# Two score pairs back to back, casting transfers issued earlier, small copies for the up stack, and mask tables computed on the chip

### What does this kernel compute?

```python
# attention over a paged cache; 8 query heads (H), 4 key heads (G), 64 wide, T = 256, D = 512
q, k, v = x @ Wq.T, x @ Wk.T, x @ Wv.T
q, k = _rope(_rms(q, q_norm_scale), pos), _rope(_rms(k, k_norm_scale), pos)   # pos = kv_lens + t
# rows k, v are written into pages, the last writer wins; the pages are gathered again
allowed = (kpos <= pos) & (kpos > pos - 256)
p = softmax(where(allowed, q @ k_all.T * SCALE, -inf))
a = (p @ v_all) @ Wo.T
# feed-forward, 2048 hidden, 4-bit weights with a scale for each 64, and low-rank terms of rank 16
x2 = relu(a @ dequant(w_up) + b_up + a @ up_lora_a @ up_lora_b)
out = x + x2 @ dequant(w_down) + b_down + x2 @ dn_lora_a @ dn_lora_b
```

### What does the change do?

TensorE issues the scores of pairs 0 and 1 back to back, then 2 `keep_busy` products, and 1 between the first two transposes; the other 12 of the 15 go. The third pass of pair 0 waits for the low part of the keys by itself, and the transposes of the last key tile and of the second query tile move a pair or half a pair later. Rotation is one instruction in place of two, with the sign in the sine table, and the products with the cosines are written in place. ScalarE's step on the mask table goes; GpSimd and VectorE make the table from iotas, and VectorE makes both masks before the projection's weights are split. GpSimd issues the casting transfers of `upB` and `upA` ahead of its products for the second query tile. The low part of `upB` is computed folded, 68 x 512 in place of 33 x 2048, and put in place by 8 small transfers ahead of the weights of steps 3 to 8. The negated factors go, since the query scale is negative.

```diff
-            sp.dma_start(steep[:], masks_in).then_inc(masks_dma, 16)
             sp.dma_start(ffn[:], ffn_in).then_inc(ffn_dma, 16)
-            sp.dma_start(upB_raw[low_and_bias, :], up_b[low_and_bias, :]).then_inc(lora_in, 16)
+            sp.dma_start(folded[0][0:FOLDS * FOLDED, :], up_fold).then_inc(lora_in, 16)
             sp.dma_start(dnB_raw[low_rows, :], dn_b[low_rows, :]).then_inc(lora_in, 16)
...
-            sp.wait_ge(q_rstd, TT)
+            sp.wait_ge(q_rstd, Q_FACTORS)
             sp.dma_start(wo_raw[:], wo).then_inc(wo_in, 16)
+
+            sp.wait_ge(upB_high, 16)
+            sp.wait_ge(lora_l, UP_B)
+            for c in range(FOLDS):
+                cols, first = slice(c * (F // FOLDS), (c + 1) * (F // FOLDS)), c * FOLDED
+                for row, n in ((low_rows.start, LR), (low_rows.start + LR, FOLDED)):
+                    sp.dma_start(upB[row:row + n, cols].bitcast(F32), folded[2][first:first + n, :].bitcast(F32)).then_inc(upB_low, 16)
+
             for j in range(EARLY, SLOTS):
...
+            nc.gpsimd.iota(band.bitcast(I32), pattern=[[1, KQ * P]], base=0, channel_multiplier=-1).then_inc(numbered, 1)
+            nc.gpsimd.iota(before.bitcast(I32), pattern=[[1, KT * P]], base=0, channel_multiplier=0).then_inc(numbered, 1)
+            pool.wait_ge(numbered, 5)
+            nc.gpsimd.tensor_scalar(before, before.bitcast(I32), -STEEP, STEEP * T, ALU.mult, ALU.add).then_inc(steep_ready, 1)
...
+            key_sines(2)
             key_factor(2, 4)
-            mask_of(0)
-            query_product(qm1, "C", 1, qm1_pool)
-            query_product(qm2, "S", 1, qm2_ready)
+            cast(upB[:], up_b, upB_high)
+            cast(folded[1][folds, :], up_fold, fold_high)
+            cast(upA[:], up_a, upA_high)
             key_sines(KT - 1)
             key_factor(3, 5)
+            query_product(qm1, "C", 1, qm1_pool)
+            query_product(qm2[1], "S", 1, qm2_pool)
 
             pool.wait_ge(qm1_pool, 1)
-            pool.wait_ge(qm2_ready, TT)
-            a, b, o = [v.rearrange("p (h e d) -> p h e d", h=H, e=2) for v in (qm1[1][:], qm2[1][:], qrot[:])]
-            nc.gpsimd.tensor_tensor(o[:, :, 0, :], a[:, :, 0, :], b[:, :, 1, :], ALU.subtract).then_inc(qr_pool, 1)
-            nc.gpsimd.tensor_tensor(o[:, :, 1, :], a[:, :, 1, :], b[:, :, 0, :], ALU.add).then_inc(qr_pool, 1)
-            mask_of(1)
-            for dst, src, done in ((upB, up_b, upB_high), (upA, up_a, upA_high), (dnA, dn_a, dnA_high), (dnB, dn_b, dnB_high)):
-                nc.gpsimd.dma_start(dst[:], src).then_inc(done, 16)
-            query_factor(1, 6)
-
-
-            for i in range(UP_B):
-                at = slice(i * (F // UP_B), (i + 1) * (F // UP_B))
-                if i == 0:
-                    pool.wait_ge(lora_in, 16 * 2)
-                    pool.wait_ge(upB_high, 16)
-                    pool.wait_ge(q_rstd, TT)
-                else:
-                    pool.wait_ge(lora_l, i)
-                nc.gpsimd.tensor_tensor(upB[low_and_bias, at], upB_raw[low_and_bias, at], upB[low_and_bias, at].bitcast(F32),
-                                        ALU.subtract).then_inc(lora_l, 1)
-            for i, (w, col, n) in enumerate(((upA, C_UPA, KD), (dnA, C_DNA, HT))):
-                if i == 0:
-                    pool.wait_ge(ffn_dma, 16)
-                    pool.wait_ge(upA_high, 16)
-                    pool.wait_ge(lora_l, UP_B)
-                else:
-                    pool.wait_ge(dnA_high, 16)
+            pool.wait_ge(qm2_pool, 1)
+            a, b, o = [v.rearrange("p (h e d) -> p h e d", h=H, e=2) for v in (qm1[:], qm2[1][:], qrot[:])]
+            nc.gpsimd.tensor_tensor(o, a, b[:, :, ::-1, :], ALU.add).then_inc(qr_pool, 1)
+            query_factor(1, slice(0, H // 2), 6)
+            cast(dnA[:], dn_a, dnA_high)
+            cast(dnB[:], dn_b, dnB_high)
+            query_factor(1, slice(H // 2, H), 7)
+
+            pool.wait_ge(lora_in, 16 * 2)
+            pool.wait_ge(fold_high, 16)
+            pool.wait_ge(q_rstd, Q_FACTORS)
+            nc.gpsimd.tensor_tensor(folded[2][folds, :], folded[0][folds, :], folded[1][folds, :].bitcast(F32), ALU.subtract).then_inc(lora_l, 1)
...
+            dve.wait_ge(numbered, 4)
+            after(nc.vector.tensor_scalar(sm[0][:], band.bitcast(I32), 0, None, ALU.is_gt))
+            after(nc.vector.scalar_tensor_tensor(out=sm[1][:], in0=band.bitcast(I32), scalar=float(T), in1=sm[0][:], op0=ALU.is_le, op1=ALU.mult))
+            banded = then(nc.vector.tensor_scalar(band, sm[1][:], -1.0, BIG, ALU.add, ALU.mult))
...
+            dve.wait_ge(steep_ready, 1)
+            dve.wait_ge(kv_neg_ready, 1)
+            nc.vector.tensor_scalar(before, before, kv_neg[:, 0:1], 0.0, ALU.add, ALU.max).then_inc(before_ready, 1)
+            until(banded)
+            dve.wait_ge(before_ready, 1)
+            for t in range(TT):
+                nc.vector.tensor_tensor(mask[t][:], before[:, t * P:t * P + KQ * P], band, ALU.subtract).then_inc(mask_ready, 1)
...
-                nc.vector.tensor_tensor(o[:, :, 0, :], a[:, :, 0, :], b[:, :, 1, :], ALU.subtract).then_inc(done, 1)
-                nc.vector.tensor_tensor(o[:, :, 1, :], a[:, :, 1, :], b[:, :, 0, :], ALU.add).then_inc(done, 1)
-
-            def query_product(dst, kind, ready, done):
+                nc.vector.tensor_tensor(o, a, b[:, :, ::-1, :], ALU.add).then_inc(done, 1)
+
+            def query_sines():
+                dve.wait_ge(q_ready, 1)
+                dve.wait_ge(sin_ready, 2)
+                heads = lambda v: v.rearrange("p (h d) -> p h d", h=H)
+                nc.vector.tensor_tensor(heads(qm2[0][:]), heads(q_bank[0][:]), rope["S"][:, 0:1, :].to_broadcast([P, H, HD]), ALU.mult).then_inc(qm2_ready, 1)
+
+            def query_cosines():
                 dve.wait_ge(q_out, 1)
-                dve.wait_ge(ready, 2)
-                nc.vector.tensor_tensor(dst[0][:].rearrange("p (h d) -> p h d", h=H), q_bank[0][:].rearrange("p (h d) -> p h d", h=H),
-                                        rope[kind][:, 0:1, :].to_broadcast([P, H, HD]), ALU.mult).then_inc(done, 1)
+                dve.wait_ge(cos_ready, 2)
+                dve.wait_ge(qm2_ready, 1)
+                heads = q_bank[0][:].rearrange("p (h d) -> p h d", h=H)
+                nc.vector.tensor_tensor(heads, heads, rope["C"][:, 0:1, :].to_broadcast([P, H, HD]), ALU.mult).then_inc(qm1_ready, 1)
 
             def rotate_queries():
                 dve.wait_ge(qm1_ready, 1)
                 dve.wait_ge(qm2_ready, 1)
                 dve.wait_ge(q_sums, H)
-                rotate(qrow[0][:], qm1[0][:], qm2[0][:], H, qr_ready)
+                rotate(qrow[0][:], q_bank[0][:], qm2[0][:], H, qr_ready)
...
-            def turn_scales(t):
-                dve.wait_ge(q_rstd, t + 1)
-                nc.vector.tensor_scalar(turned[:, t, :], rstd[:, KT + t, :], -1.0, None, ALU.mult).then_inc(scales_turned, 1)
-
-            token_low(2)
             cosines(1)
             key_cosines(0)
+            token_low(2)
             cosines(0)
-            query_product(qm1, "C", cos_ready, qm1_ready)
             rotate_keys(0)
-            query_product(qm2, "S", sin_ready, qm2_ready)
+            query_sines()
+            token_low(3)
+            query_cosines()
             key_cosines(1)
             rotate_queries()
-            token_low(3)
             scale_keys(0)
             rotate_keys(1)
+            key_cosines(2)
             keep_old_keys(0)
-            key_cosines(2)
-            key_sines(2)
             scale_keys(1)
+            keep_old_keys(1)
             rotate_keys(2)
-            keep_old_keys(1)
             scale_keys(2)
+            key_low(0, slice(0, 1))
             query_low(0)
-            turn_scales(0)
-
-            for m in range(G // 2):
-                for t in range(KQ):
-                    key_low(t, slice(m, m + 1))
+            for t in range(1, KQ):
+                key_low(t, slice(0, 1))
+            for t in range(KQ):
+                key_low(t, slice(1, 2))
...
             project_rows(2)
+            project_rows(3, range(2))
             transpose_queries(0)
-            project_rows(3, range(2))
+            project_rows(3, range(2, 3))
             transpose_keys(0)
-            project_rows(3, range(2, 3))
+            project_rows(3, range(3, KD))
             transpose_keys(1)
-            pe.wait_ge(k_sums, G * 2)
-            pe.wait_ge(row_out, 2)
             transpose_keys(2)
-            project_rows(3, range(3, KD))
-            keep_busy(pt_bank[1], 2)
...
-                    pe.wait_ge(kl, KQ)
+                    pe.wait_ge(kh, KQ)
                     pe.wait_ge(q_out, TT)
                 if pair == 1:
 
...
                     pe.wait_ge(ql, TT)
                     pe.wait_ge(kl, KL_TILES + 1)
                 for i in range(3):
+                    if pair == 0 and i == 2:
+                        pe.wait_ge(kl, KQ)
...
-            for pair in range(PAIRS + 2):
```

(127 more changed lines are left out.)

41 lines of the change are left out of this document (13 added, 28 removed).

### What does the profiler show before the change?

One profiled execution on the slowest core, in us unless ns is written; L12 is line 12 of the kernel. 1 busy time (PEld: TensorE's weight loads), 2 busy tenths in 40 slices (PEclk: granted clock), 3 DMA queues, 4 the chain that ended last, 5 costly groups with the idle time before them and its releaser, 6 DMA issues.

```text
span 123.7 us, 2236 instructions; the slowest of 8 cores (122.0 to 123.7 us)
## 1 busy us (share of the span) xinstructions
PE 117.8 (95%) x752; PEld 100.8 (81%) x752; DVE 96.9 (78%) x237; ACT 65.4 (53%) x192; POOL 65.9 (53%) x71
## 2 busy tenths in 40 slices
PE   6999999897999999999999999999999999999990
PEld 6994456685688888889988999999999999999860
DVE  1779686899989776999898879999999999431032
ACT  4010475999677796878924555465456454311000
POOL 3304572788999915997692440355448696400000
PEclk9999999999999999999999999999999999999998
DMA  3899568299996099999970000554454500000004
GB/s 68 146 284 352 204 199 200 73 334 236 335 327 212 16 270 307 291 310 306 281 293 29 0 0 5 170 169 172 167 172 172 166 7 0 5 0 0 0 1 168
DMA packets 6295, 19.94 MB, mean 161 GB/s; under 512 B 747, under 2 KB 1515, under 8 KB 5867
## 3 DMA queue, kind: packets, MB, share of 16 engines
q1 hardware_dynamic: 4972, 15.79, 40.8%
q0 software_dynamic: 1024, 3.80, 10.7%
q10 hardware_dynamic: 288, 0.22, 1.1%
HBM read 19.28 MB, written 0.52 MB: 160 GB/s over the span
## 4 chain that ended last, share of the span: by engine, by line
PE 87%; POOL 5%; DVE 3%; issue 1%; ACT 1%; DVEq 0%; POOLq 0%
PE bank L1002 48%; PE bank L1147 8%; PE bank L1029 6%; PE bank L1129 5%; PE bank L1019 5%; PE bank L1117 5%; PE bank L1011 4%; POOL rstd L372 2%; PE bank L1038 2%; PE bank L1213 2%; POOL km L379 1%; POOL rope_S L406 1%; ACT sq L503 1%; PE bank L1070 1%; PE bank L1153 1%
## 5 line engine op out<-in xcount | busy, mean ns | idle before, releaser
L457 POOL TENSOR_TENSOR low<-full,high 128x512 fp32r<-128x512 f32 x16 | 22.2, 1393 | 21.3 <-ACT high L588 21.3
L588 ACT ACTIVATE high<-full 128x512 fp32r<-128x512 f32 x21 | 12.9, 629 | 11.1 <-DVE full L934 11.0
L1002 PE MATMUL bank<-x1H,high 128*128 128x256 f32 x64 | 18.2, 285 | 0.0
L1002 PE MATMUL bank<-x1H,low 128*128 128x256 f32 x64 | 18.0, 281 | 0.0
L1002 PE MATMUL bank<-x1L,high 128*128 128x256 f32 x64 | 17.9, 280 | 0.0
L934 DVE SCALAR_TENSOR_TENSOR full<-int,s_up 128x512 f32<-128x512 int32 x16 | 17.2, 1077 | 0.0
L1002 PE MATMUL bank<-high,x2H 128*128 128x512 f32 x32 | 12.6, 395 | 0.0
L1002 PE MATMUL bank<-high,x2L 128*128 128x512 f32 x32 | 12.6, 395 | 0.0
L1002 PE MATMUL bank<-low,x2H 128*128 128x512 f32 x32 | 12.6, 394 | 0.0
L1002 PEld LDWEIGHTS bank<-x1H,high 128*128 128x128 f32 x64 | 12.1, 189 | 0.6
L1002 PEld LDWEIGHTS bank<-x1H,low 128*128 128x128 f32 x64 | 12.1, 189 | 0.6
(11 more groups left out here) (178 smaller groups left out, 300.3 us busy)
## 6 DMA issues: line engine op xcount, KB each, us to landing
int<-w_steps SPq DMA_DIRECT2D x16, 512.0 KB, 10.1
wkv_raw<-wkv SPq DMA_DIRECT2D x2, 512.0 KB, 10.3
s_up<-s_up_in SPq DMA_DIRECT2D x1, 1024.0 KB, 8.1
upB<-up_b POOLq DMA_DIRECT2D x1, 1024.0 KB, 7.9
wo_raw<-wo SPq DMA_DIRECT2D x1, 1024.0 KB, 8.3
dnA<-dn_a POOLq DMA_DIRECT2D x1, 768.0 KB, 9.7
xT_raw<-xT SPq DMA_DIRECT2D x2, 256.0 KB, 6.8
wq_raw<-wq SPq DMA_DIRECT2D x2, 256.0 KB, 7.0
```

Source lines behind the costliest of these rows:

```text
L457: nc.gpsimd.tensor_tensor(low_w, full_w, high_w.bitcast(F32), ALU.subtract).then_inc(low_up, 1)
L588: nc.scalar.activation(half_of(slots[j % SLOTS][HIGH], half), full_of(j, half), ACT.Copy).then_inc(high, 1)
L1002: mm = nc.tensor.matmul(dst, w, m, start=(first and i == 0), stop=(last and i == len(pairs) - 1))
```

### How long did it take before?

| quantity | value |
|---|---|
| median of 3 runs | 125.74 us (125.17 to 125.75) |
| profiled execution | 125.56 us, span 123.7 us on its slowest core |
| PE (TensorE) busy | 117.8 us, 95% |
| DVE (VectorE) busy | 96.9 us, 78% |
| ACT (ScalarE) busy | 65.4 us, 53% |
| POOL (GpSimd) busy | 65.9 us, 53% |
| mean granted clock of the cores | 0.997 to 1.000 |
| chain that ended last, by engine | PE 87%, POOL 5%, DVE 3%, ACT 1% |

### Faster or slower?

Run time went down by 1.5%.

The changed kernel took 123.33 us (123.28 to 123.94, 5 runs) against 125.17 us (124.69 to 125.75, 5 runs) for the kernel before in the same set: a ratio of 0.985, 95% interval 0.981 to 0.989, or 1.84 us less. The forecast was 2.6 us less. In the runs with the late casts five of six executions were disturbed (in the profiled one two cores had a granted clock of 0.82 and 0.83), so of that experiment only the undisturbed cores and the one undisturbed time are used.

What follows compares the result with a forecast made beforehand. TensorE was taken as the bound; 1.0 us from sooner transposes, 1.15 us from fillers behind them and 0.46 us from those before the first scores made 2.6 us, giving 123.1 us, range 121.8 to 125.2 us.

Steps and rivals of the forecast that it cites:

- Main cause: From the first scores to the end TensorE bounds the kernel; its fillers take time, and removing most gains 2.6 us together.
- What the waits allow: Between 34 and 40 us, the removal is worth only what the readiness of the next operands allows.
- the first transposes 1.0 us sooner: Transposes begun at 37.82 us could begin at about 36.8, after the first exponential's sum; pair 1's scores fill the wait.
- the second block of fillers: Behind the first transposes: 1.39 us of filler, of which about 0.25 us stays, so 1.15 us gained.
- the fillers ahead of the first scores: Just before pair 0's scores: 0.46 us of filler goes too, if the keys are ready, as they should be.
- a short new wait at the second query tile: In the later pairs: VectorE has little slack to catch up, so this wait can take back some tenths.
- The feed-forward is unchanged and shifts as a whole: After the later pairs: the feed-forward keeps its length and only starts sooner.
- The mask work ... I take to be hidden: Before the projection: mask work moved to VectorE was taken to be hidden, adding no time.
- The small transfers ahead of the weights of steps 3 to 8: Loads of steps 3 to 8, now behind small transfers, were taken to be hidden.
- Later pairs stay bound by TensorE: Later pairs: TensorE was busy for all 18.00 us there and stays the bound; VectorE had 15.66 us of work.
- The strongest way to the other side: Idle gaps halve the granted clock: score work stretches 4 to 5 us, kernel about 127.5 us; 0.09 chance of slower overall.

### Why was the prediction right, and by how much it was off?

All stretches below are medians of the 8 cores, read from the traces; "later pairs" means from pair 4's scores to the last product with the values.

**Main cause: right.** The prediction said that TensorE is the bound and that its filler products are time. The kernel got faster because TensorE no longer runs 12 of the 15 fillers and does pair 1's scores while the first exponential is made. With the old order and 13 fillers put back and all else as changed, the kernel took 125.41 us in place of 123.33, and 1.78 us of the 2.13 us that the changed kernel saves from the last token transposes to the end were gone. Order and fillers hold most of the gain; they were put back together, so their shares are not known apart.

**What the waits allow: right, one term too small.** It put the first transposes 1.0 us sooner, bounded by the first exponential; first scores to first transposes went from 3.27 to 2.21 us, 1.06. It put 1.15 us on the second block of fillers; from the first transposes to pair 2's scores it went from 2.41 to 1.08 us, 1.33, part of it because the last key tile's transposes, 0.22 us, moved a pair later. It put 0.46 us on the fillers ahead of the first scores; last token transposes to first scores went from 9.32 to 8.48 us, 0.84. With the new order alone on the kernel before this stretch was 8.88 us, 0.44 less, so the fillers were worth about what they were put at, and the other 0.40 us come with the rest of the change.

**What was given back: mis-sized.** The prediction allowed "a short new wait at the second query tile" to "take back some tenths", and left it out of the sum. Pair 2 to pair 4 grew from 6.13 to 7.10 us, 0.97. In it are the 0.22 us of moved transposes and 0.43 us of idle TensorE, waiting for the low part of the second query tile. Where pair 4 read the first query tile in its place, the stretch was 0.50 us shorter, and the whole path 0.44 (93.12 against 93.56 us). The remaining 0.3 us lie ahead of the first products with the values. These rows are from the timeline of the changed kernel's slowest core:

```profile
38.04 0.52 DVE L834 COPY_PREDICATED kvrow<-keep_old,old 128x256 f32<-128x256 int32 x1
38.66 0.85 PE L1154 MATMUL bank<-kvrow,pt 128*128 128x64 f32 x6 [0.16 <-issue]
39.82 1.28 POOL L445 TENSOR_TENSOR qrot<-qm 128x512 f32<-128x512 f32 x1
...
41.73 0.62 PE L1068 MATMUL bank<-squares,qrot 128*128 128x128 f32 x4
...
42.94 0.58 ACT L539 ACTIVATE qsH<-bank 128x512 fp32r<-128x512 f32 x1
...
43.55 0.69 DVE L868 TENSOR_TENSOR qsL<-bank,qsH 128x512 fp32r<-128x512 f32 x1 [1.44 <-ACT qsH L539]
...
44.34 0.44 PE L1124 MATMUL bank<-kkH,qsH 64*128 64x384 f32 x2 [0.43 <-issue]
```

The first products with the values wait for VectorE to put the old rows in place, which ended at 38.56 us; they began at 38.66. With the masks back on GpSimd that step took 0.79 us for 0.52, and pair 2 to pair 3 grew by 0.27 us. No run took this wait away by itself. As to the second query tile, its rotation ended at 41.10 us, TensorE took it at 41.73, behind a transpose, and ScalarE at 42.94, behind other rounds: the wait is made of places in in-order queues more than of work.

**"The feed-forward is unchanged and shifts as a whole": wrong.** It took 52.84 us in place of 52.49 on every core, with the same instructions. An unused tile of 64 bytes where the negated factors had lain brought back 52.49: slots 3 to 8 of the weights had moved. What it is about the address stays open.

**"The mask work ... I take to be hidden": partly wrong.** First to last token transposes took 8.36 us in place of 8.12. With only the two mask subtractions back on GpSimd it was 8.29 us, and it was 8.27 to 8.41 us in runs that left them on VectorE, so the two subtractions do not show in it; which of VectorE's other new or moved steps holds the 0.24 us wasn't tried. The small transfers ahead of the weights of steps 3 to 8 were hidden, as it said: without them every stretch stayed the same.

**"Later pairs stay bound by TensorE": right, but on a narrow edge.** They took 15.01 us in place of 15.36, a gain that was not forecast and that no run puts down to one piece. With the new order alone on the kernel before, they took up to 16.91 us and the kernel 125.61 us, level with before. There GpSimd's subtraction of 1.8 us and VectorE's unpacking of a weight met, and 0.68 us became 2.22. The prediction looked at VectorE's busy time (15.66 of 18.00 us) and not at what GpSimd runs beside it. Moving that one subtraction brought the later pairs to 15.21 us, and so shows the meeting as their cause; the same subtraction then met another of VectorE's, and the kernel stayed at 125.34 us. The changed kernel isn't free of it either: on one core an unpacking took 1.91 us beside that subtraction, and its later pairs 15.29.

**What makes the order pay in the changed kernel** is thus in the rest of the change, and in none of the three pieces that were undone alone: without the early casts the kernel took 123.36 us, without the folding 123.17 us, and the masks on GpSimd cost 0.36 us on the path. The single-instruction rotation and the dropped negation weren't tried alone. The order alone shows where they may act: its last key tile's rotation ran as two instructions of 0.82 us each beside GpSimd's, and one of 0.42 us does it in the changed kernel.

**The strongest way to the other side didn't come.** The prediction gave a chance to a granted clock that falls to half once the fillers are gone. It was 0.997 or more on all cores with 3 fillers as with 15.

Together, over the whole path from the first token transposes: gained 0.84 + 2.39 + 0.35 = 3.58 us, given back 0.24 + 0.97 + 0.35 = 1.56 us, which leaves 2.0 us; 1.84 us were timed, for 2.6 forecast. That 123.1 us came so near to 123.33 is in part luck: the gains were larger than the sum had them, the losses weren't in it, and it was taken off a median of 125.74 us, where the kernel before took 125.17 in the same set.

### What carries over to other kernels?

Fillers on the engine that bounds the kernel are the first time to look for, and a wait filled with the next pair's real work is worth the wait it covers. But read the gain against what the other in-order engines have ready two stages later: here 0.97 of 3.58 us went back there, 0.22 of it as work that had only moved. And ask of every long instruction on GpSimd which instruction on VectorE it will now meet, as an order that shifts work by a microsecond can lose more in one meeting than it gained.

### What did the runs show that was not expected?

- 64 bytes of address of the weights in SBUF changed a feed-forward step from 3.03 to 3.06 us of products, 0.35 us over the kernel, on every core and with the same instructions; the padded kernel undid it.
- An unpacking of 0.68 us took 2.22 us beside a GpSimd subtraction of 1.81 us that had started 0.14 us sooner. In the changed kernel without the folding an unpacking that began 1.1 us behind the same subtraction took 1.32 us, and the later pairs stayed at 15.01 us.
- Cores that run the same program differed by 1.9 us in the later pairs (15.01 to 16.91 us) with the new order alone. On core 2 GpSimd began its subtractions 0.9 us after pair 4's scores, on core 0 3.2 us after, where it had waited for a transfer. The time of the kernel is that of its slowest core.
